# Recommendation tower on one core: one-hot chunks of two tables in one instruction of 512 columns, descriptor ring of 4 KB

## The chip, the core and the metric

The kernel runs on one core of a Trainium2 chip. The metric is the device time of one execution in microseconds; the median of the runs shown counts. The engines are TensorE (PE, with its weight loads PEld), VectorE (DVE), ScalarE (ACT), GpSimd (POOL) and SyncE (SP). Each runs its own instructions in order and they meet only through semaphores.

## What is computed

2048 samples each pick one row of 128 numbers out of each of 26 tables. The 26 rows are dotted with a dense row and with each other, and the results go through three layers (shapes, in the reference's words):

```python
e = jnp.stack([tbl_0[ids[:, 0]], tbl_1[ids[:, 1]], ..., tbl_25[ids[:, 25]]], axis=1)
sd = jnp.einsum('bfd,bd->bf', sparse_values, dense_features)
ss = jnp.einsum('bfd,bgd->bfg', sparse_values, sparse_values)
pairs = ss[:, iu, ju]
z = jnp.concatenate([dense_features, sd, pairs], axis=1)
h = jnp.concatenate([z, r_dense_features], axis=1)
h = jnp.maximum(h @ W_top1 + b_top1, 0.0)   # 607 x 512
h = jnp.maximum(h @ W_top2 + b_top2, 0.0)   # 512 x 256
y = h @ W_top3                               # 256 x 1
```

`sparse_values` is `e`. One table has 125,000 rows, seven have 12,500, ten 1,250, and eight 1,000.

## The kernel before

The batch is worked in eight **halves** (`NHALF`) of 256 samples, k = 0 to 7; a half has two **tiles** of 128 samples, t = 0 and 1. The rows of the 26 tables come in two ways.

**Gathered tables** (18, `GATHERED`). GpSimd issues one indirect DMA for each table and tile (line 359), so 36 a half and 288 in all. They land in `emb[:, t]`; a tile's next gathers need only the new index (`index_ready`), which VectorE copies (`stage`) when TensorE has transposed the tile before. TensorE transposes each gathered block (`turn`, line 408) into `turn_ps`, four tables to a group, the last group two (waiting on `gathered`), and ScalarE, or for two groups of tile 1 VectorE (`turn_copy`), copies the group into `embT`.

**Hot tables** (8 of 1,000 rows, `HOT`). They stay on chip, each as a high and a low part (`hot_hi`, `hot_lo`) in eight pieces of 125 rows. Their rows are looked up by matmul (`look_up`, line 389): for a table n VectorE makes a **unit** of one-hots, eight chunks of 125 partitions by 256 samples (`one_hot`, line 804: `is_equal` of the cast ids `ids_cast` with a column of `row_id`), and TensorE multiplies each chunk with the high and the low piece, 16 matmuls a table, 128 a half. There is room for `UNITS` = 3 units. Three units of the next half are made ahead during the later part of a half (`one_hot_ahead`, between copies of dots and after the two turn copies); the other five are made while TensorE looks up, each when the unit three back is read (`hot_done`). TensorE waits for each unit (`onehot_ready`).

A half of TensorE is then, in order (`half`): the look-ups of the 8 tables; the transposes of tile 0 with layer 2 of the half two back between them; the dots of tile 0 (`gram`, line 428); layer 3; the transposes of tile 1 with layer 1 of the half before between them; the dots of tile 1. VectorE's half: the low parts of h1 (`h1_lo_out`, named h_lo in the profile), the one-hots of the look-up, two dense copies (`dense_rows`), then the chunks ahead mixed with copies of dots, low parts and turn copies. The dots go to HBM (`spill`) and come back in another layout through SP's queue. SP also loads the ids, spread over the partitions, in two parts (`load_cast`): those of the units made ahead, and the others. In the first half VectorE also splits the tables and weights (`split`) as they land, and at the end a shorter path of its own finishes half 7.

GpSimd writes the descriptors of its gathers into a ring in SBUF, whose size the program sets when it is created.

Of the kernel before, what the change touches and what calls it, by code (L numbers as in the profile page):

```python
# [25 lines left out]
HALF, TILE, SPG = 256, 128, 4  # L26
# [18 lines left out]
M1, M2 = H1 // 128, H2 // 128  # L45
# [10 lines left out]
GB = JT // 4  # L56
UNITS = 3
HB = (NH + 1) // 2
# [55 lines left out]
def build(nc, ids_tiles, ids_hot, dense_t, tables, w1_dense, w1_pairs, b1, w2, b2, w3, spill, y):  # L114
# [4 lines left out]
    with ctx:  # L119
# [119 lines left out]
        def _(sp):  # L239
# [17 lines left out]
            def load_job(j):  # L257
# [16 lines left out]
            sp.dma_start(index[:, :, :], ids_tiles[:, 0:2, :]).then_inc(s_index, 16)  # L274
            sp.dma_start(ids_cast[:, 0:HALF], bass.AP(ids_hot.tensor, ids_hot.offset, [[0, 128], [1, HALF]]))\
              .then_inc(s_cast_first, 16)
            load_job(0)
            load_cast(0, 0, 1)
            load_job(1)
# [91 lines left out]
        def _(pe):  # L371
            def hot(k, n, first):

                b = n // 2
                if n % 2 == 0:
                    pe.wait_ge(hot_in, HB * k + b + 1)
                if k and n in (0, 2):
                    pe.wait_ge(dots_v, 2 * GB * k - 3 + n // 2)
                    pe.wait_ge(dots_a, 2 * GB * k - 3 + n // 2)
                if first:  # L380
                    pe.wait_ge(split_lo, n + 1)
                pe.wait_ge(onehot_ready, NH * k + n + 1)
                out = hot_ps[b % 2][:, (n % 2) * HALF:(n % 2 + 1) * HALF]
                look_up(out, hot_hi[:, n, :], hot_lo[:, n, :], n % UNITS).then_inc(hot_done, 1)
# [392 lines left out]
        def _(dve):  # L777
# [21 lines left out]

            def one_hot(n, chunks=range(HOT_CH)):  # L800

                ids = ids_cast[0:HOT_K, n * HALF:(n + 1) * HALF]
                for c in chunks:
                    out = nc.vector.tensor_scalar(onehot[0:HOT_K, n % UNITS, c, :], ids, row_id[0:HOT_K, c:c + 1], None,  # L804
                                                  ALU.is_equal)
                if c == HOT_CH - 1:
                    out.then_inc(onehot_ready, 1)

            def one_hot_again(k, n):
                dve.wait_ge(hot_done, NH * k + n - UNITS + 1)  # L810
                one_hot(n)

# [43 lines left out]
            def first_half():  # L856
                dense_rows(0)
                for n in range(UNITS, NH):
                    one_hot_again(0, n)
                    split(n)  # L860
# [10 lines left out]
                one_hot_ahead(4, 12)  # L871
# [9 lines left out]
                dots_out(0, 1, {}, {b: (16 + b, 1) for b in range(GB)})  # L881

            def half(k):
                q, p, last = k - 1, k - 2, k == NHALF - 1
                if p >= 0:
                    h1_lo_out(p, 0)
                    h1_lo_out(p, 1)
                one_hot_again(k, UNITS)
                if p >= 0:
                    h1_lo_out(p, 2)  # L890
                    h1_lo_out(p, 3)
                for n in range(UNITS + 1, NH):
                    one_hot_again(k, n)
                dense_rows(k)
                if not last:
                    dve.wait_ge(s_cast[0], 16 * (k + 2))
                    dve.wait_ge(hot_done, NH * (k + 1))
                    one_hot_ahead(0, 8)
                    stage_next(k, 0)
                    one_hot_ahead(8, 4)  # L900
                dots_out(k, 0, {3: lambda: pair_lo(q, 0), 5: lambda: pair_lo(q, 1)},
                         {} if last else {b: (12 + i, 1) for i, b in enumerate((0, 1, 6, 7))})
                if p >= 0:
# [5 lines left out]
                for g in range(GR):  # L909
                    if TURNS[GR + g] == "v":  # L910
                        turn_copy(dve, copy, k, 1, g)
                        if not last:
                            one_hot_ahead(*((16, 4) if g == 1 else (20, 4)))
                if not last:
# [12 lines left out]
            dve.wait_ge(s_rowid_f, 1)  # L927
            for n in range(UNITS):

                dve.wait_ge(s_cast_first if n == 0 else s_cast[0], 16)  # L930
                one_hot(n)
                split(n)
            dve.wait_ge(s_cast[1], 16)
# [88 lines left out]
```

## Time and profile before

| | us |
|---|---|
| median of 3 runs | 403.58 (403.39 to 403.71) |
| the profiled execution | 402.44 |
| its span, first to last instruction | 400.5 |
| TensorE busy | 360.1 (90%) |
| VectorE busy | 283.0 (71%) |
| GpSimd busy | 278.1 (69%) |
| ScalarE busy | 183.0 (46%) |

Times in the rows are microseconds from the start of the span unless they say ns. A busy share is an average over stages with different limits; what ends a stage is read from the chain of waits, from the waits of one line, and from the timeline, where an instruction that can't be told from its neighbours is merged with them ("x8").

### The profile page before, as it was taken

The numbers are of one execution on the slowest core, as the hardware profiler recorded it, in microseconds if no ns is written. First come the engines' busy times: TensorE is split into PE (matmuls) and PEld (weight loads), VectorE is DVE, ScalarE is ACT, GpSimd is POOL, SyncE is SP. The second block draws the span as 40 slices with busy tenths as digits, with TensorE's granted clock in tenths as the row PEclk, the third lists the DMA queues.
The fourth block names the chain that finished last, engine by engine and source line by source line (L and its number), as shares of the span: only waits on it lengthen the run. The fifth ranks groups of instructions, "written<-read, shape, count | busy, mean of one in ns | idle before, by whom it ended". The sixth has DMA issues, their size and how long they took to land.

```text
span 400.5 us, 8371 instructions
## 1 busy us (share of the span) xinstructions
PE 360.1 (90%) x3001; PEld 350.2 (87%) x3001; DVE 283.0 (71%) x909; ACT 183.0 (46%) x494; POOL 278.1 (69%) x295
## 2 busy tenths in 40 slices
PE   0766849989999999999999999999999999999897
PEld 0755839969998999899998999899998999899797
DVE  5997487979588757958588757959497857914343
ACT  2345524145542736245532736155523745164542
POOL 6777777777777777777777777777777777775000
PEclk9999687999999999999999999999999999999999
DMA  7995511642354133431353134331354135331000
GB/s 193 264 242 180 182 54 53 177 120 87 93 140 142 58 89 106 121 123 52 106 145 133 55 93 120 101 123 55 105 139 137 56 94 134 89 122 47 13 2 1
DMA packets 39654, 43.53 MB, mean 109 GB/s; under 512 B 26709, under 2 KB 31086, under 8 KB 39615
## 3 DMA queue, kind: packets, MB, share of 16 engines
q1 hardware_dynamic: 30399, 24.12, 21.0%
q0 software_dynamic: 9216, 18.89, 16.8%
q8 instruction: 24, 0.39, 0.4%
q14 instruction: 15, 0.12, 0.1%
HBM read 38.13 MB, written 4.85 MB: 107 GB/s over the span
## 4 chain that ended last, share of the span: by engine, by line
PE 59%; DVE 31%; ACT 4%; DMA 3%; issue 2%; SPq 1%; DVEq 0%
DVE onehot L804 26%; PE misc_ps L471 15%; PE hot_ps L428 14%; PE dots_ps L428 14%; PE turn_ps L408 7%; PE hot_ps L389 4%; DMA h<-tbl 3%; DVE h_lo L783 2%; PE misc_ps L524 2%; ACT h_hi L646 1%; DVE hot_lo L783 1%; ACT embT L646 1%; DMA pairs_all<-w_pairs 1%; ACT dots L646 1%; PE hot_ps L471 1%
## 5 line engine op out<-in xcount | busy, mean ns | idle before, releaser
L359 POOL DMA_INDIRECT emb<-tbl,index x288 | 277.3, 963 | 89.3 <-issue 86.6
L804 DVE TENSOR_SCALAR onehot<-ids_cast,row_id 125x256 fp32r<-125x256 int32 x512 | 161.7, 383 | 16.9 <-PE hot_ps L389 12.5
L389 PE MATMUL hot_ps<-onehot,hot_hi 125*128 125x256 f32 x512 | 129.2, 292 | 23.3 <-DVE hot_lo L783 16.9
L389 PE MATMUL hot_ps<-onehot,hot_lo 125*128 125x256 f32 x512 | 125.4, 284 | 0.0
L389 PEld LDWEIGHTS hot_ps<-onehot,hot_hi 125*128 125x128 f32 x512 | 98.7, 193 | 29.1 <-issue 18.8
L389 PEld LDWEIGHTS hot_ps<-onehot,hot_lo 125*128 125x128 f32 x512 | 98.9, 193 | 0.0
L646 ACT ACTIVATE embT<-hot_ps 128x256 f32<-128x256 f32 x64 | 28.1, 520 | 89.5 <-PE hot_ps L389 89.5
L428 PE MATMUL hot_ps<-embT 128*122 128x104 f32 x512 | 63.2, 278 | 4.3 <-ACT embT L646 3.6
L428 PEld LDWEIGHTS hot_ps<-embT 128*122 128x122 f32 x512 | 60.5, 196 | 5.2 <-issue 3.6
L779 DVE COPY dots<-hot_ps 32x104 f32<-32x104 f32 x128 | 32.8, 256 | 43.1 <-PE hot_ps L428 41.5
L428 PE MATMUL dots_ps<-embT 128*122 128x104 f32 x512 | 61.2, 273 | 0.0
L428 PEld LDWEIGHTS dots_ps<-embT 128*122 128x122 f32 x512 | 58.8, 191 | 0.0
L646 ACT ACTIVATE embT<-turn_ps 128x512 f32<-128x512 f32 (+1 forms) x64 | 39.4, 652 | 28.4 <-PE turn_ps L408 28.2
L408 PE MATMUL turn_ps<-ident,emb 128*128 128x128 f32 x288 | 40.8, 277 | 8.3 <-DVE embT L779 4.9
L646 ACT ACTIVATE dots<-hot_ps 32x104 f32<-32x104 f32 (+1 forms) x128 | 31.8, 249 | 33.1 <-PE hot_ps L428 31.7
L408 PEld LDWEIGHTS turn_ps<-ident,emb 128*128 128x128 f32 x288 | 32.9, 144 | 10.8 <-issue 10.7
L779 DVE COPY dots<-dots_ps 32x104 f32<-32x104 f32 x128 | 32.8, 256 | 12.6 <-PE dots_ps L428 11.0
L646 ACT ACTIVATE dots<-dots_ps 32x104 f32<-32x104 f32 (+1 forms) x128 | 31.8, 249 | 14.6 <-PE dots_ps L428 13.1
L471 PE MATMUL misc_ps<-pairs_lo,w1p_hi 128*128 128x256 f32 (+1 forms) x84 | 23.7, 282 | 0.0
L471 PE MATMUL misc_ps<-pairs_hi,w1p_hi 128*128 128x256 f32 (+1 forms) x84 | 23.7, 282 | 0.0
L471 PE MATMUL misc_ps<-pairs_hi,w1p_lo 128*128 128x256 f32 (+1 forms) x84 | 23.5, 280 | 0.0
L783 DVE TENSOR_TENSOR h_lo<-h,h_hi 128x256 fp32r<-128x256 f32 x32 | 12.3, 420 | 11.1 <-ACT h_hi L646 11.0
(111 smaller groups left out, 328.2 us busy)
## 6 DMA issues: line engine op xcount, KB each, us to landing
ids_cast<-ids_hot SPq DMA_DIRECT2D x9, 640.0 KB, 4.4
spill<-dots SPq DMA_DIRECT2D x28, 169.0 KB
emb<-tbl,index POOLq DMA_INDIRECT x288, 2.5
ids_cast<-ids_hot SPq DMA_DIRECT2D x8, 384.0 KB, 3.7
dots<-tbl SPq DMA_DIRECT2D x3, 448.0 KB
pairs_all<-tbl SPq DMA_DIRECT2D x3, 448.0 KB
dense<-dense_t SPq DMA_DIRECT2D x9, 128.0 KB
h<-tbl SPq DMA_DIRECT2D x2, 448.0 KB
```

The lines of the kernel that those rows point to most:

```text
L359: pool.indirect_dma_start(emb[:, t, n * D:(n + 1) * D], None, tables[table], bass.IndirectOffsetOnAxis(index[:, t, table:table + 1], 0)).t ...
L389: mm = nc.tensor.matmul(out, part[:, c * D:(c + 1) * D], onehot[0:HOT_K, unit, c, :], start=(c == 0 and part is high), stop=(c == HOT_CH - ...
L408: mm = nc.tensor.transpose(turn_ps[u % 2][:, m * 128:(m + 1) * 128], emb[:, t, n * D:(n + 1) * D], ident[:, :])
L428: mm = nc.tensor.matmul(out[:, :, 0:COLS], group.rearrange("d s r -> d (s r)")[:, 1:PACKED + 1], group[:, :, 0:COLS], start=True, stop=True)
L471: mm = nc.tensor.matmul(out, w, x, start=start and n == 0, stop=stop and n == len(terms) - 1)
L524: mm = nc.tensor.matmul(ps[:, a:a + 1], h2[:, c, a * 128:(a + 1) * 128], w3s[:, c:c + 1], start=(c == 0), stop=(c == M2 - 1))
L646: return nc.scalar.activation(out, in_, ACT.Copy)
L779: return nc.vector.tensor_copy(out, in_)
L783: return nc.vector.tensor_tensor(out, full, high, ALU.subtract)
L804: out = nc.vector.tensor_scalar(onehot[0:HOT_K, n % UNITS, c, :], ids, row_id[0:HOT_K, c:c + 1], None, ALU.is_equal)
```

## The change

One instruction now makes a chunk for two neighbouring tables: both units' ids, 512 columns, are compared with one column of `row_id`, and the result goes to two rows of `onehot`, 2048 elements apart. There is room for four units instead of three; four are made ahead, in 16 instructions, and two pairs while TensorE looks up. A pair waits until both units that it overwrites are read, and TensorE waits for pairs, at even tables. The places of the chunks ahead are set anew, and the h_lo of a half all come ahead of its look-up one-hots. The first cast takes the ids of two units. The ring is created with 4096 bytes a partition instead of the default.

```diff
-UNITS = 3
+UNITS = 4
...
-                pe.wait_ge(onehot_ready, NH * k + n + 1)
+                if n % 2 == 0:
+                    pe.wait_ge(onehot_ready, NH * k + n + 2)
...
-            def one_hot(n, chunks=range(HOT_CH)):
-
-                ids = ids_cast[0:HOT_K, n * HALF:(n + 1) * HALF]
+            def one_hot(b, chunks=range(HOT_CH)):
+
+                ids = ids_cast[0:HOT_K, 2 * b * HALF:(2 * b + 2) * HALF].rearrange("p (u n) -> p u n", u=2)
+                unit = 2 * b % UNITS
                 for c in chunks:
-                    out = nc.vector.tensor_scalar(onehot[0:HOT_K, n % UNITS, c, :], ids, row_id[0:HOT_K, c:c + 1], None,
-                                                  ALU.is_equal)
+                    out = nc.vector.tensor_scalar(onehot[0:HOT_K, unit:unit + 2, c, :], ids, row_id[0:HOT_K, c:c + 1],
+                                                  None, ALU.is_equal)
...
-            def one_hot_again(k, n):
-                dve.wait_ge(hot_done, NH * k + n - UNITS + 1)
-                one_hot(n)
+            def one_hot_again(k, b):
+                dve.wait_ge(hot_done, NH * k + 2 * b + 2 - UNITS)
+                one_hot(b)
...
-                    one_hot_ahead(0, 8)
+                    one_hot_ahead(0, 6)
                     stage_next(k, 0)
-                    one_hot_ahead(8, 4)
+                    one_hot_ahead(6, 2)
...
-    nc = _bacc.Bacc("TRN2", target_bir_lowering=False, num_devices=1)
+    nc = _bacc.Bacc("TRN2", target_bir_lowering=False, num_devices=1, dynamic_dma_scratch_size=4096)
```

The look-up part of a half from k = 2 on, on VectorE (onehot is a chunk, h_lo a low part of h1, embT<-dense a dense copy), before:

```order
L783 TENSOR_TENSOR h_lo<-h,h_hi 128x256 [waits h1_hi_ready]
L804 TENSOR_SCALAR onehot<-ids_cast,row_id 125x256 [waits hot_done]
L804 TENSOR_SCALAR onehot<-ids_cast,row_id 125x256 x7
L783 TENSOR_TENSOR h_lo<-h,h_hi 128x256 [waits h1_hi_ready] x2
L804 TENSOR_SCALAR onehot<-ids_cast,row_id 125x256 [waits hot_done]
L804 TENSOR_SCALAR onehot<-ids_cast,row_id 125x256 x7
```

and now:

```order
L784 TENSOR_TENSOR h_lo<-h,h_hi 128x256 [waits h1_hi_ready] x3
L806 TENSOR_SCALAR onehot<-ids_cast,row_id 125x2x256 [waits hot_done]
L806 TENSOR_SCALAR onehot<-ids_cast,row_id 125x2x256 x7
L806 TENSOR_SCALAR onehot<-ids_cast,row_id 125x2x256 [waits hot_done]
L806 TENSOR_SCALAR onehot<-ids_cast,row_id 125x2x256 x7
L780 COPY embT<-dense 128x128 [waits s_dense]
```

Five units, 40 chunks of 256 columns, stood in the look-up (the last three units follow the rows shown in the same form); now two pairs, 16 chunks of 512, stand there, and all of h_lo is ahead of them.

The chunks ahead on VectorE, behind the dense copies and around the turn copies of tile 1, before:

```order
L804 TENSOR_SCALAR onehot<-ids_cast,row_id 125x256 [waits hot_done,s_cast0]
L804 TENSOR_SCALAR onehot<-ids_cast,row_id 125x256 x7
L779 COPY index<-ids_sb 128x26 [waits turn_full]
L804 TENSOR_SCALAR onehot<-ids_cast,row_id 125x256 x4
...
L779 COPY embT<-turn_ps 128x128x4 [waits turn_full]
L804 TENSOR_SCALAR onehot<-ids_cast,row_id 125x256 x4
```

and now:

```order
L806 TENSOR_SCALAR onehot<-ids_cast,row_id 125x2x256 [waits hot_done,s_cast0]
L806 TENSOR_SCALAR onehot<-ids_cast,row_id 125x2x256 x5
L780 COPY index<-ids_sb 128x26 [waits turn_full]
L806 TENSOR_SCALAR onehot<-ids_cast,row_id 125x2x256 x2
...
L780 COPY embT<-turn_ps 128x128x4 [waits turn_full]
L806 TENSOR_SCALAR onehot<-ids_cast,row_id 125x2x256 x3
```

The bursts keep their places: 8 chunks became 6 of twice the width, 4 became 2, each 4 behind a turn copy became 3, and of the four single chunks between copies of dots two are left. GpSimd's instructions are the same in both kernels.

## Rows read from the trace of the kernel before

**Rows 1.** Page, costliest groups: line, engine, tiles, count | busy us, mean ns | idle before.
```profile
L359 POOL DMA_INDIRECT emb<-tbl,index x288 | 277.3, 963 | 89.3 <-issue 86.6
L804 DVE TENSOR_SCALAR onehot<-ids_cast,row_id 125x256 fp32r<-125x256 int32 x512 | 161.7, 383 | 16.9 <-PE hot_ps L389 12.5
```

**Rows 2.** Chain that ended last, look-up of half 5 and end of half 6's: start, us, what.
```profile
247.42 2.30 DVE onehot L804 x8
...
250.39 9.95 DVE onehot L804 x32
260.38 2.18 PE hot_ps L389 x16
...
304.96 2.18 PE hot_ps L389 x16
```

**Rows 3.** Line 389 between 245 and 263 us: durations, first and last start, waits.
```profile
L389 PE MATMUL hot_ps<-onehot,hot_hi x64: 278/283/386, 245.1 to 262.2; 125*128 125x256 f32 x64
...
  DVE onehot L804: 1.9, 5
```

**Rows 4.** Line 359, the gathers: ns min/median/max, first and last start; waits; landing.
```profile
L359 POOL DMA_INDIRECT emb<-tbl,index x288: 940/944/1969, 3.4 to 367.2; - x144
...
  DVE index L779: 0.9, 3
...
DMA to landing us min/median/max: 2.4/2.5/7.7
```

**Rows 5.** Timeline of GpSimd: last gather of tile 1 in halves 0, 1, 6, 7.
```profile
50.15 0.94 POOL L359 DMA_INDIRECT emb<-tbl,index  x1 [0.30 <-issue]
...
95.73 0.94 POOL L359 DMA_INDIRECT emb<-tbl,index  x1 [0.30 <-issue]
...
322.04 0.94 POOL L359 DMA_INDIRECT emb<-tbl,index  x1 [0.30 <-issue]
...
367.21 0.94 POOL L359 DMA_INDIRECT emb<-tbl,index  x1 [0.30 <-issue]
```

**Rows 6.** Timeline of TensorE: last transposes of tile 1 (halves 1, 6, 7), two layer matmuls.
```profile
101.80 0.38 PE L408 MATMUL turn_ps<-ident,emb 128*128 128x128 f32 x2
...
323.10 0.28 PE L471 MATMUL misc_ps<-dense_hi,w1d_lo 128*128 128x256 f32 x1
323.22 0.28 PE L471 MATMUL misc_ps<-dense_lo,w1d_hi 128*128 128x256 f32 x1
...
324.47 0.44 PE L408 MATMUL turn_ps<-ident,emb 128*128 128x128 f32 x2
...
376.18 0.38 PE L408 MATMUL turn_ps<-ident,emb 128*128 128x128 f32 x2
```

**Rows 7.** Timeline, narrow windows: VectorE instructions and the gathers that start beside them.
```profile
260.42 0.28 DVE L779 COPY embT<-dense 128x128 f32<-128x128 f32 x1
...
260.51 0.99 POOL L359 DMA_INDIRECT emb<-tbl,index  x1 [0.30 <-issue]
...
262.94 0.35 DVE L804 TENSOR_SCALAR onehot<-ids_cast,row_id 125x256 fp32r<-125x256 int32 x1
...
262.94 0.87 DVE L804 TENSOR_SCALAR onehot<-ids_cast,row_id 125x256 fp32r<-125x256 int32 x3
...
263.06 1.05 POOL L359 DMA_INDIRECT emb<-tbl,index  x1 [0.30 <-issue]
...
256.76 0.34 DVE L804 TENSOR_SCALAR onehot<-ids_cast,row_id 125x256 fp32r<-125x256 int32 x1
...
256.77 0.94 POOL L359 DMA_INDIRECT emb<-tbl,index  x1 [0.30 <-issue]
...
257.29 0.55 DVE L804 TENSOR_SCALAR onehot<-ids_cast,row_id 125x256 fp32r<-125x256 int32 x1
```

**Rows 8.** Groups by line and shape, VectorE: count | busy us, mean ns | idle before.
```profile
L783 DVE TENSOR_TENSOR h_lo<-h,h_hi 128x256 fp32r<-128x256 f32 x32 | 12.3, 420 | 11.1 <-ACT h_hi L646 11.0
L783 DVE TENSOR_TENSOR pairs_lo<-pairs_all,pairs_hi 128x512 fp32r<-128x512 f32 x7 | 4.8, 693 | 0.2
```

More of the change, by code:

```diff
@@ L274, in _ @@
             sp.dma_start(index[:, :, :], ids_tiles[:, 0:2, :]).then_inc(s_index, 16)
-            sp.dma_start(ids_cast[:, 0:HALF], bass.AP(ids_hot.tensor, ids_hot.offset, [[0, 128], [1, HALF]]))\
+            sp.dma_start(ids_cast[:, 0:2 * HALF], bass.AP(ids_hot.tensor, ids_hot.offset, [[0, 128], [1, 2 * HALF]]))\
               .then_inc(s_cast_first, 16)
             load_job(0)
-            load_cast(0, 0, 1)
+            load_cast(0, 0, 2)
             load_job(1)
@@ L798, in stage_next @@
                 stage(t, 2 * k + t + 2)
-            def one_hot(n, chunks=range(HOT_CH)):
-                ids = ids_cast[0:HOT_K, n * HALF:(n + 1) * HALF]
+            def one_hot(b, chunks=range(HOT_CH)):
+                ids = ids_cast[0:HOT_K, 2 * b * HALF:(2 * b + 2) * HALF].rearrange("p (u n) -> p u n", u=2)
+                unit = 2 * b % UNITS
                 for c in chunks:
-                    out = nc.vector.tensor_scalar(onehot[0:HOT_K, n % UNITS, c, :], ids, row_id[0:HOT_K, c:c + 1], None,
-                                                  ALU.is_equal)
+                    out = nc.vector.tensor_scalar(onehot[0:HOT_K, unit:unit + 2, c, :], ids, row_id[0:HOT_K, c:c + 1],
+                                                  None, ALU.is_equal)
                 if c == HOT_CH - 1:
-                    out.then_inc(onehot_ready, 1)
-            def one_hot_again(k, n):
-                dve.wait_ge(hot_done, NH * k + n - UNITS + 1)
-                one_hot(n)
+                    out.then_inc(onehot_ready, 2)
+            def one_hot_again(k, b):
+                dve.wait_ge(hot_done, NH * k + 2 * b + 2 - UNITS)
+                one_hot(b)
             def dense_rows(k):
@@ L857, in first_half @@
                 dense_rows(0)
-                for n in range(UNITS, NH):
-                    one_hot_again(0, n)
-                    split(n)
+                for b in range(UNITS // 2, HB):
+                    one_hot_again(0, b)
+                    split(2 * b)
+                    split(2 * b + 1)
                 split(TJ)
@@ L870, in first_half @@
                 nc.vector.tensor_tensor(v[:, 0:H1], v[:, 0:H1], v[:, H1:2 * H1], ALU.add).then_inc(s_fold, 1)
-                one_hot_ahead(4, 12)
+                one_hot_ahead(4, 8)
                 for g in range(GR):
@@ L880, in first_half @@
                 nc.vector.memset(feats[:, 2, :], 0.0).then_inc(feats_clear, 1)
-                dots_out(0, 1, {}, {b: (16 + b, 1) for b in range(GB)})
+                dots_out(0, 1, {}, {b: (8 + b, 1) for b in range(4, GB)})
             def half(k):
@@ L885, in half @@
                 if p >= 0:
[L886 to L893, printed above, removed]
+                    for i in range(M1):
+                        h1_lo_out(p, i)
+                for b in range(UNITS // 2, HB):
+                    one_hot_again(k, b)
                 dense_rows(k)
@@ L897, in half @@
                     dve.wait_ge(hot_done, NH * (k + 1))
-                    one_hot_ahead(0, 8)
+                    one_hot_ahead(0, 6)
                     stage_next(k, 0)
-                    one_hot_ahead(8, 4)
+                    one_hot_ahead(6, 2)
                 dots_out(k, 0, {3: lambda: pair_lo(q, 0), 5: lambda: pair_lo(q, 1)},
-                         {} if last else {b: (12 + i, 1) for i, b in enumerate((0, 1, 6, 7))})
+                         {} if last else {0: (8, 1), 7: (9, 1)})
                 if p >= 0:
@@ L912, in half @@
                         if not last:
-                            one_hot_ahead(*((16, 4) if g == 1 else (20, 4)))
+                            one_hot_ahead(*((10, 3) if g == 1 else (13, 3)))
                 if not last:
@@ L927, in _ @@
             dve.wait_ge(s_rowid_f, 1)
[L928 to L932, printed above, removed]
+            for b in range(UNITS // 2):
+                dve.wait_ge(s_cast_first if b == 0 else s_cast[0], 16)
+                one_hot(b)
+                split(2 * b)
+                split(2 * b + 1)
             dve.wait_ge(s_cast[1], 16)
```

## The prediction

> **What bounds the kernel now.** I read the page's costliest groups first [rows 1]: GpSimd (POOL) issues 288 gathers, 0.963 us each, with 86.6 us of "issue" between them; VectorE (DVE) makes 512 one-hot chunks, 161.7 us busy. Both hide behind a TensorE that is 90% busy, so shares settle nothing. The chain of waits of one half-batch [rows 2] shows what the change aims at: from 247.42 to 260.34 the chain lies on VectorE, 40 one-hot chunks in 2.30 and 9.95 us with two h_lo between them, and only then on the last look-up (2.18 us). The look-up matmuls of that half start at 245.1, the last pair at 262.2, and the next matmul could start at 262.4 [rows 3]. Matmuls of 256 columns follow each other every 0.12 us (323.10, 323.22 in [rows 6]), so the stage's 128 need 15.3 us; it takes 17.3 us, and 1.9 us of that are five waits for one-hots [rows 3].
>
> The chain hides a second bound. The gathers run from 3.4 to 367.2 us and wait for an index only three times, 0.9 us in all [rows 4]: GpSimd is never held up by the other engines' progress, it just issues. Undisturbed, one gather takes 0.944 us plus 0.30, that is one every 1.247 us [rows 4, 5]; 36 of them, one half, need 44.9 us. TensorE's half is shorter: the same place of the chain comes at 260.38 and 304.96 [rows 2], 44.6 us apart. So the gathers lose ground. For the second tile of half 1 the last gather was issued at 95.73, landed some 2.5 us later (98.2) and was transposed at 101.80: 3.6 us to spare. For half 6 it was issued at 322.04, landed at about 324.5, and its transposes ran at 324.47 [rows 5, 6]: nothing to spare. Over those six halves, from 50.15 to 322.04, 216 gathers took 271.9 us, 2.5 us more than 216 x 1.247, or 0.42 us a half [rows 5]. Whatever TensorE gains ahead of 324.47 is therefore worth nothing by itself; it only waits there. What counts is when the 252nd gather lands, and the 76.0 us behind it.
>
> **The port.** Where do the 0.42 us come from? A gather that starts while VectorE is inside certain instructions is longer by what is left of them [rows 7]. A dense copy of 128 columns starts at 260.42, the gather at 260.51 takes 0.99 instead of 0.94: the copy held it for 0.14 us from its start. A chunk of 256 columns starts at 262.94, the gather at 263.06 takes 1.05: held for 0.22. But for the first, the other long gathers of the timeline start under such a chunk or copy, or under a tensor-tensor. In the other direction, the chunk that starts at 257.29, half a microsecond into the gather of 256.77, takes 0.55 instead of 0.34. In an unbroken stream the two fall into step: four chunks to one gather, one chunk in four stalled by 0.2 us, each gather at 0.94. A chunk at 256.76, only 0.01 ahead of its gather, costs it nothing.
>
> That is the rule of the Trainium skill's page "SBUF — State Buffer", section "SBUF: two separate sides": GpSimd and a VectorE instruction in a two-port mode share one pair of ports, and whichever comes first has it for its whole instruction. The rows agree, except that a gather asks only near its start and once in the middle. Taken alone the rule would let every gather beside a stream of longer chunks wait half of a hold, 0.18 us, ten times a half, and the time would come to about 411.
>
> **The change, part by part.**
> *Chunks of 512 columns.* Three chunks in a row take 0.87 us [rows 7], 0.26 us from start to start. A plain tensor-tensor goes from 420 to 693 ns between 256 and 512 columns [rows 8], 1.05 ns a column, at which 256 columns alone would be 0.27 us: so the one-hots stream faster than that. Between the 128-column copy and the 256-column chunk the hold grows by 0.08 us, about half of 1.05 ns a column. I take 0.133 us for 256 further columns: a chunk of 512 every 0.395 us, holding the port for 0.35. The bounds are 0.26 (nothing added) and 0.53 (1.05 ns a column). Two old chunks cost 0.52, so VectorE saves 0.13 us for each of 256 new chunks, 33 us, nearly all of it beside waits.
> *Look-up stage.* Four units are ready ahead, so TensorE runs 64 matmuls, 7.7 us, without a wait. VectorE may start the third pair once two units are read (3.9 us) and needs 8 x 0.395 = 3.2 us, with a stall or two 3.6; the same for the fourth. A pair costs TensorE 3.84 us, so TensorE is no longer held: 17.3 becomes 15.4, a gain of 1.9 us in each of seven halves. The four h_lo, now ahead of the chunks, are done within those 3.9 us.
> *More ahead.* 16 chunks of 512 instead of 24 of 256: 6.3 us against 6.3. They stand between copies of dots and behind the two turn copies, where VectorE waits for TensorE; no cost.
> *Casts.* The first cast is 256 KB instead of 128 KB and the first half starts a little later or earlier; that ends before 324.47 and costs nothing.
> *Ring of 4 KB.* A gather lands 2.4 to 7.7 us after its issue [rows 4], so two or three, at most six, are under way. The long gathers have a VectorE instruction over their start, as said, so I see no price of the ring; bounds zero and the rival below.
> *Gathers.* This is the term that decides. A new chunk blocks a gather that starts 0.04 to 0.35 us after it. Over all phases of a stream with one chunk each 0.395 us that is 0.31 x 0.31 / 2 / 0.395 = 0.12 us a gather. The step of four to one is gone: three chunks make 1.19 us, too little for a gather's 1.247, and a fourth straddles the next one. A half streams 32 x 0.395 = 12.6 us, ten gathers, 1.2 us. Two things add: 0.2 of the 0.42 us that other instructions cause, and bursts in bad phase. A chunk stalled in the gather's middle goes on 0.72 us after the gather's start; the chunk behind it starts at 1.11, 0.13 ahead of the next gather, and costs it 0.22; five bursts a half could each do that. So from 1.0 (streams alone, kindly placed) to 2.4 us a half; I take the middle, 1.7, since nothing in the rows favours either end. Against 0.42 that is 1.28 us a half more, six halves: 7.7 us (3.5 to 11.9).
>
> *The sum.* The 252nd gather comes 7.7 us later; from there to the end 76.0 us remain, less 1.9 for the last look-up stage. In the last half the gathers are no bound: the final one, issued at 367.21 and landed at 369.7, is transposed at 376.18 [rows 5, 6], 6.5 us to spare, of which 1.9 and some 0.7 go. Span 400.5 + 7.7 - 1.9 = 406.3. The profiled execution took 402.44 around its span of 400.5, the median 403.58; I add the difference of 5.8 to the median: **409.4**, slower by 1.4%. With 1.0 us a half it is 405.2, with 2.4 it is 413.6.
>
> **The rivals.**
> *Gathers keep their pace.* The step of one gather and its chunks finds a new form without loss. Then the 324.47 stays and only the last half gains: 403.58 - 1.9 = 401.7. For it: the step exists now. Against it: 3 x 0.395 and a stall of 0.2 is 1.39, not 1.247. It turns the sign where a half's loss stays below 0.42 + 1.9/6 = 0.74 us.
> *One column per 1.05 ns.* If the two-row destination ends the faster streaming, a chunk takes 0.53 us, but holds no port. The gathers lose only the other 0.2 us a half, 1.3 us earlier at the 252nd; a pair of units needs 4.2 us against 3.84, the stage gains 0.9: 403.58 - 2.2 = 401.4. Against it: the dense copies write strided rows and show the short hold.
> *The ring is too short.* If each refill of a quarter of the ring must wait for landings, a gather waits some 1.6 us (2.5 less 0.94) now and then; every fourth gather would cost 63 x 1.6 = 101 us. For it: fewer gathers fit. Against it: at most six are under way.
> By the skill's page "DMA: Bandwidth & Descriptors", section "The descriptor swizzle", with nine 16-byte descriptors an engine, 4 KB holds an estimated 28 gathers; nine refills at 1.6 us would make 14 us. No row shows the depth.
> *Nothing moves.* The losses come to 0.6 to 0.9 us a half and cancel the 1.9.
>
> **How the numbers follow.** Slower through the port: 0.72, of which 0.06 beyond 413. Ring: 0.04, slower. Gathers keep pace: 0.10, one column per 1.05 ns: 0.08, both faster. Nothing moves: 0.06. About 0.2%, 0.8 us, is what a measurement here can tell from no change. Faster 0.18, same 0.06, slower 0.76. The range takes the port's case, "nothing moves" and the pace-keeping rival at 401.7: from 401.6 to 413.0, which leaves out some 0.18.
>
> **What would show it.** One-hot chunks 0.39 to 0.40 us apart where nothing stalls them; no TensorE wait for one-hots in the look-up, which takes 15.4 us; gathers of 1.05 to 1.25 us beside streams, and 216 of them in some 279 us instead of 271.9; TensorE waiting for gathers ahead of the second tile's last transposes from about half 2 on; the chain on DMA or GpSimd there. Wrong it is if the gathers stay at 0.94 beside the streams, if a chunk takes 0.5 us or more, or if gathers are long where VectorE is idle.

## The result and the profile after

The changed kernel takes **424.10 us** (median of 4 runs, 421.89 to 424.88), the kernel before, run beside it, 403.64: a ratio of 1.050, with a 95% interval from 1.046 to 1.054. The forecast was 409.4 with a range up to 413.0. The sign was right; the size was out by more than three to one (5.8 us forecast, 20.5 measured). The profiled execution took 423.61 us, its span is 421.6.

The page's costliest groups after, columns as in [rows 1]:

```profile
L359 POOL DMA_INDIRECT emb<-tbl,index x288 | 300.7, 1044 | 89.4 <-issue 85.9
...
L806 DVE TENSOR_SCALAR onehot<-ids_cast,row_id 125x512 fp32r<-125x512 int32 x256 | 110.7, 494 | 40.1 <-PE hot_ps L390 36.2
```

VectorE saves 51 us on the one-hots (161.7 to 110.7). GpSimd's 288 gathers cost 23.4 us more (277.3 to 300.7). The waits of TensorE say which of the two counts (line waited for: total us, times, longest):

```profile
PE turn_ps L409 <- DMA emb<-tbl,index: 33.3, 12, 5.0
PE hot_ps L390 <- DVE hot_lo L784: 15.5, 4, 10.4
```

No row is left for TensorE waiting on one-hots. In its place TensorE waits for gathered rows twelve times, 33.3 us in all; the kernel before has no such wait. The chain that ended last, from half 5 on, shows both (start, us, what):

```profile
309.71 15.36 PE hot_ps L390 x128
...
342.38 0.94 POOL emb L359
343.33 0.30 issue
343.63 3.32 DMA emb<-tbl,index
346.96 0.04 issue
347.00 0.69 PE turn_ps L409 x2
```

All 128 look-up matmuls of half 6 run as one piece, 15.36 us, where [rows 2] had VectorE's one-hots. Then the chain goes over to GpSimd and ends on the landing of the last gather of tile 1. The timeline of GpSimd, the last gather of tile 1 in halves 0, 6 and 7 (rows of before: [rows 5]):

```profile
58.94 0.95 POOL L359 DMA_INDIRECT emb<-tbl,index  x1 [0.30 <-issue]
...
343.63 0.94 POOL L359 DMA_INDIRECT emb<-tbl,index  x1 [0.30 <-issue]
...
390.72 0.95 POOL L359 DMA_INDIRECT emb<-tbl,index  x1 [0.30 <-issue]
```

These rows carry the account. At the end of half 0 GpSimd is already **8.8 us** late (58.94 against 50.15). At the end of half 6 it is 21.6 us late (343.63 against 322.04), so halves 1 to 6 add **12.8 us**: 216 gathers took 284.7 us instead of 271.9, which is 15.3 over 216 x 1.247, or 2.55 a half against 0.42. The transposes behind that gather start at 347.00, in [rows 6] at 324.47: 22.5 later, the last 0.9 because this gather's rows came 3.3 us after its start and not 2.4 (why is not shown). From there to the end it is 74.6 us against 76.0. Span: 400.5 + 8.8 + 12.8 + 0.9 - 1.4 = 421.6.

How a gather loses its time is seen in two narrow windows. First half 6, VectorE and then GpSimd:

```profile
313.60 3.26 DVE L806 TENSOR_SCALAR onehot<-ids_cast,row_id 125x512 fp32r<-125x512 int32 x8 [1.08 <-PE hot_ps L390]
```

```profile
313.89 1.10 POOL L359 DMA_INDIRECT emb<-tbl,index  x1 [0.30 <-issue]
315.30 1.68 POOL L359 DMA_INDIRECT emb<-tbl,index  x1 [0.30 <-issue]
317.28 0.94 POOL L359 DMA_INDIRECT emb<-tbl,index  x1 [0.30 <-issue]
```

Eight wide chunks run from 313.60 to 316.86; one takes 0.48, so they start (3.26 - 0.48) / 7 = 0.397 us apart and the eighth starts at 316.38. If each holds the port for 0.35 us, the prediction's estimate, the last hold ends at 316.73. The gather of 315.30 ends at 316.98, a quarter of a microsecond behind the last hold, though it started 1.4 us ahead of that: it came through only when the stream broke. Now half 0, where two splits of the hot tables (hot_lo) follow the chunks:

```profile
27.46 3.25 DVE L806 TENSOR_SCALAR onehot<-ids_cast,row_id 125x512 fp32r<-125x512 int32 x8
30.63 1.22 DVE L784 TENSOR_TENSOR hot_lo<-dots,hot_hi 125x1024 fp32r<-125x1024 f32 x1
31.76 1.22 DVE L784 TENSOR_TENSOR hot_lo<-pairs_all,hot_hi 125x1024 fp32r<-125x1024 f32 x1
```

```profile
28.76 1.28 POOL L359 DMA_INDIRECT emb<-tbl,index  x1 [0.30 <-issue]
30.34 3.45 POOL L359 DMA_INDIRECT emb<-tbl,index  x1 [0.31 <-issue]
```

The gather of 30.34 starts under the last chunk (30.23), loses the port to the split of 30.63 and again to that of 31.76, and ends at 33.79: it lost 2.5 us in one go.

### The profile page after: what moved, and what is told of

Its sections match the earlier page's. It is cut to its first block, busy times and chain, and to the rows that moved or that the text cites. A ratio compares the mean times of both kernels' runs of the same rounds, so it can differ in the third digit from the quotient of the medians.

```text
span 421.6 us, 8111 instructions
## 1 busy us (share of the span) xinstructions
PE 364.5 (86%) x3001; PEld 357.2 (85%) x3001; DVE 234.3 (56%) x653; ACT 183.3 (43%) x494; POOL 301.5 (71%) x295
## 4 chain that ended last, share of the span: by engine, by line
PE 54%; POOL 30%; issue 10%; DMA 4%; ACT 1%; DVE 1%; POOLq 0%
POOL emb L359 30%; PE hot_ps L390 22%; PE misc_ps L472 10%; PE hot_ps L429 7%; PE dots_ps L429 7%; PE turn_ps L409 5%; DMA emb<-tbl,index 4%; PE hot_ps L472 1%; PE turn_ps L472 1%; PE dots_ps L472 1%; PE misc_ps L525 1%; ACT embT L647 0%; DMA index<-ids_tiles 0%; PE misc_ps L450 0%; DVE index L780 0%
## 5 line engine op out<-in xcount | busy, mean ns | idle before, releaser
L359 POOL DMA_INDIRECT emb<-tbl,index x288 | 300.7, 1044 | 89.4 <-issue 85.9
L806 DVE TENSOR_SCALAR onehot<-ids_cast,row_id 125x512 fp32r<-125x512 int32 x256 | 110.7, 494 | 40.1 <-PE hot_ps L390 36.2
L390 PEld LDWEIGHTS hot_ps<-onehot,hot_hi 125*128 125x128 f32 x512 | 100.6, 197 | 16.1 <-issue 13.6
L390 PEld LDWEIGHTS hot_ps<-onehot,hot_lo 125*128 125x128 f32 x512 | 100.8, 197 | 0.0
L409 PE MATMUL turn_ps<-ident,emb 128*128 128x128 f32 x288 | 45.6, 293 | 35.0 <-DMA emb<-tbl,index 33.3
L429 PE MATMUL hot_ps<-embT 128*122 128x104 f32 x512 | 61.5, 274 | 2.0 <-ACT embT L647 1.3
L780 DVE COPY embT<-turn_ps 128x512 f32<-128x512 f32 x16 | 11.6, 724 | 33.4 <-PE turn_ps L409 33.3
L685 ACT ACTIVATE h<-misc_ps,b1s 128x256 f32<-128x256 f32 x28 | 11.7, 470 | 38.9 <-PE misc_ps L472 38.8
L472 PE MATMUL misc_ps<-pairs_hi,w1p_hi 128*128 128x256 f32 (+1 forms) x84 | 25.9, 308 | 0.0
L472 PE MATMUL misc_ps<-pairs_hi,w1p_lo 128*128 128x256 f32 (+1 forms) x84 | 25.7, 306 | 0.0
```

Of the source, the lines that this page charges most:

```text
L359: pool.indirect_dma_start(emb[:, t, n * D:(n + 1) * D], None, tables[table], bass.IndirectOffsetOnAxis(index[:, t, table:table + 1], 0)).t ...
L390: mm = nc.tensor.matmul(out, part[:, c * D:(c + 1) * D], onehot[0:HOT_K, unit, c, :], start=(c == 0 and part is high), stop=(c == HOT_CH - ...
L409: mm = nc.tensor.transpose(turn_ps[u % 2][:, m * 128:(m + 1) * 128], emb[:, t, n * D:(n + 1) * D], ident[:, :])
L429: mm = nc.tensor.matmul(out[:, :, 0:COLS], group.rearrange("d s r -> d (s r)")[:, 1:PACKED + 1], group[:, :, 0:COLS], start=True, stop=True)
L472: mm = nc.tensor.matmul(out, w, x, start=start and n == 0, stop=stop and n == len(terms) - 1)
L685: out = nc.scalar.activation(h1[:, m * HALF:(m + 1) * HALF], misc_ps[(LAYER1 + i) % 2][:, m % 2 * HALF:(m % 2 + 1) * HALF], ACT.Relu, bias ...
```

## Experiments

The table is worked out from all gathers of each profile: the sum of their durations less 0.944 us each, by half. It is what the gathers lost.

```
                    half 0    1    2    3    4    5    6    7   median us
before                 3.1  0.6  0.5  0.4  0.1  0.4  0.1  0.2   403.6
after                 11.7  2.6  2.3  2.9  2.2  2.5  2.5  2.1   424.1
ring                   1.6  0.7  0.2  0.4  0.5  0.4  0.4  0.3   403.1
narrow                 2.8  0.2  0.3  0.9  0.7  0.4  0.2  0.5   409.0
first                  1.6  4.4  2.9  2.3  2.8  2.2  2.4  1.9   416.9
gap                    7.0  2.2  2.6  2.5  1.9  2.3  2.4  1.9   416.4
unit4                  2.5  0.2  0.4  0.2  0.2  0.4  0.4  0.4   400.6
first_only             9.0  0.2  0.9  0.6  0.9  0.8  0.6  0.3   409.3
wide_ahead             1.7  3.1  1.2  0.9  0.9  1.2  1.6  0.2   407.3
wide_look              2.4  2.4  2.1  2.3  1.8  2.0  2.1  1.7   411.8
```

**The ring alone (ring).** The kernel before with the ring of 4 KB.

```diff
-    nc = _bacc.Bacc("TRN2", target_bir_lowering=False, num_devices=1)
+    nc = _bacc.Bacc("TRN2", target_bir_lowering=False, num_devices=1, dynamic_dma_scratch_size=4096)
```

> The kernel before with nothing changed but the ring of 4 KB. Port theory (the long gathers come from VectorE instructions that hold the shared port): 403.6 us, gathers 0.963 us on average, 252nd gather issued at about 322. Ring theory (a quarter of the ring makes GpSimd wait): gathers get longer whatever VectorE does, well over 410 us; if the ring is all of the loss, 424.

Measured: 403.07 us against 402.97, ratio 1.0016 [0.9992, 1.0040]; the gathers' mean is 0.959 us. No price of the ring can be seen, so that rival is out, and with it the 14 us worked out in the prediction from the Trainium skill's page "DMA: Bandwidth & Descriptors", section "The descriptor swizzle".

**Narrow chunks in the changed order (narrow).** Pairs, waits and places of the changed kernel, but each chunk of 512 columns as two of 256.

```diff
                 for c in chunks:
-                    out = nc.vector.tensor_scalar(onehot[0:HOT_K, unit:unit + 2, c, :], ids, ...)
+                    for u in range(2):
+                        ids = ids_cast[0:HOT_K, (2 * b + u) * HALF:(2 * b + u + 1) * HALF]
+                        out = nc.vector.tensor_scalar(onehot[0:HOT_K, unit + u, c, :], ids, ...)
```

> The changed kernel with each instruction of 512 columns made as two of 256 (pairs, four units, order, waits and ring unchanged). Port theory: from half 1 on the gathers fall back into step with four chunks, 45.3 us for 36 of them instead of 47.5, which takes back some 13 us of the 20; the two table splits in a row in the first half stay and with them most of its 9 us, so 408 to 413 us. Ring theory or a cost of the pairs' order: stays near 424. Look-up: VectorE needs 16 x 0.31 = 5.0 us for a pair against TensorE's 3.84, so waits for one-hots come back.

Measured: 409.02 us, ratio 1.0136 [1.0107, 1.0164]. The gathers are back at 0.965 us; the last of half 6 ends at 323.4, as before (323.0). Even half 0 loses only 2.8 us, although the splits still come two in a row, so it is the width, not the splits' order by itself, that made 11.7. The transposes behind that gather run only at 333.1, 8 us after its rows landed (324.9), so the gathers no longer set the time. What is left of the loss is another wait, by the waits of TensorE (the same wait in the kernel before: 6.3 us, 20 times):

```profile
PE hot_ps L390 <- DVE onehot L807: 15.7, 14, 1.4
```

TensorE waits for pairs, and a narrow pair takes VectorE longer than TensorE has between two pairs. The time is where it was expected, for a reason that was not: I had thought that half 0 would still lose several microseconds. The two parts of the change lean on each other: pairs with narrow chunks cost some 6 us (409.0 against 403.0 beside it; no run takes the order of this kernel from that), and wide chunks cost the gathers.

**The first half as before (first).** The changed kernel with the first half's own one-hots at 256 columns, unit by unit, a split behind each (the first two pairs, made ahead of the rows shown, in the same way).

```diff
-                for b in range(UNITS // 2, HB):
-                    one_hot_again(0, b)
-                    split(2 * b)
-                    split(2 * b + 1)
+                for n in range(UNITS, NH):
+                    dve.wait_ge(hot_done, n - UNITS + 1)
+                    one_unit(n)
+                    split(n)
```

> The changed kernel with the first half's one-hots made as before: 256 columns, one table at a time, a table's split behind each. Port theory: gathers of the first half lose about 3 us instead of 12, the later halves are as in the changed kernel, so the 252nd gather comes 8 to 9 us earlier: 415 to 416 us. If the first half's loss is made good later (slack before the bound takes over): no change from 424.

Measured: 416.87 us, ratio 1.0351 [1.0320, 1.0382]: 7.2 us less than the changed kernel, for a change that ends 50 us into the run. Half 0 loses 1.6 us instead of 11.7, half 1 loses more (4.4 instead of 2.6), the others as in the changed kernel. GpSimd now reaches half 1 at 49.9 us, so the wide chunks made ahead from 53.1 on meet half 1's gathers; in the changed kernel they met the last of half 0.

**The port by itself (port).** Twelve gathers beside an unbroken stream of one kind of VectorE instruction, eight streams in turn.

```diff
+SEGMENTS = [("none", 0), ("ts", 128), ("ts", 256), ("ts", 384), ("ts", 512), ("ts", 768), ("ts", 1024), ("tt", 512)]
+                    pool.indirect_dma_start(emb[:, n * D:(n + 1) * D], None, tables[table], ...)
+                        out = nc.vector.tensor_scalar(wide[0:HOT_K, done % 8, 0:w or 16], ids_cast[0:HOT_K, 0:w or 16],
+                                                      row_id[0:HOT_K, 0:1], None, ALU.is_equal)
```

> No part of the model: only the port. Eight stretches of 12 gathers each beside a stream of VectorE instructions: none, is_equal chunks of 128, 256, 384, 512, 768 and 1024 columns, tensor-tensor of 512. Port theory, from holds of 0.145 + 0.00058 us a column over 128 and steps of 0.13 + 0.00052 us a column: 0.94 us a gather with none, about 0.94 to 1.0 at 128 and 256, 1.1 to 1.3 at 384 and 512, 1.3 to 1.8 at 768 and 1024, over 1.3 beside tensor-tensor. If chunks do not hold the port, 0.94 throughout.

The timeline of GpSimd, some gathers beside 256, 384, 512 and 768 columns:

```profile
49.38 0.94 POOL L163 DMA_INDIRECT emb<-tbl,index  x1 [0.30 <-issue]
...
73.63 1.02 POOL L163 DMA_INDIRECT emb<-tbl,index  x1 [0.30 <-issue]
...
94.30 1.31 POOL L163 DMA_INDIRECT emb<-tbl,index  x1 [6.43 <-DVE mark L197]
95.92 18.30 POOL L163 DMA_INDIRECT emb<-tbl,index  x1 [0.30 <-issue]
114.52 0.94 POOL L163 DMA_INDIRECT emb<-tbl,index  x1 [0.30 <-issue]
...
132.14 0.94 POOL L163 DMA_INDIRECT emb<-tbl,index  x1 [0.30 <-issue]
```

Beside 256 columns the gathers keep 0.944 us and VectorE pays: its chunks come 0.262 us apart, 0.31 on the mean. Beside 384 (0.330 apart) every gather takes 1.02 and one comes each 1.32 us, which is four chunks. Beside 512 the second gather does not come through at all until the stream ends, **18.3 us**, and VectorE never stalls (0.396 apart from first to last). Beside 768 gathers are back at 0.944, and so they are beside the tensor-tensor; beside 1024 they take 1.02. My theory had only 128 and 256 columns right: it wanted 1.1 to 1.3 us at 384 and 512, 1.3 to 1.8 at 768 and 1024 and over 1.3 beside the tensor-tensor. The rival, 0.944 throughout, is out by 384, 512 and 1024. So it is not half a hold at random: gather and stream fall into step, in a way that depends on the width, and at 512 columns VectorE wins every time.

**A longer opening between wide chunks (gap).**

```diff
                     out = nc.vector.tensor_scalar(onehot[0:HOT_K, unit:unit + 2, c, :], ids, ...)
+                    if c < HOT_CH - 1:
+                        nc.vector.memset(gap[:, gaps[0]:gaps[0] + 1], 0.0)
+                        gaps[0] += 1
```

> The changed kernel with one more VectorE instruction, a memset of one element, behind each wide chunk but the last of a call. My theory (the port is lost a second and third time because the next wide chunk starts 0.05 us behind the hold of the one before): with a longer opening between two chunks a gather is held once at most, the gathers' mean falls from 1.04 to below 1.01 us and the time to 412 to 418 us. Rival (it is the length of one hold that costs, and the opening doesn't matter): gathers at 1.04 us or more, 423 to 427 us, since the stream lasts longer.

Measured: 416.44 us, ratio 1.0323 [1.0295, 1.0351]. The time is where my theory had it, but the gathers' mean is 1.023 us, not below 1.01, so the theory holds only in part. GpSimd ends half 0 4.8 us earlier than in the changed kernel, and there its losses fall from 11.7 to 7.0. In halves 1 to 6 it gains 1.0 us in all. The timeline of GpSimd in half 6's look-up shows why:

```profile
307.26 1.02 POOL L360 DMA_INDIRECT emb<-tbl,index  x1 [0.30 <-issue]
308.58 1.32 POOL L360 DMA_INDIRECT emb<-tbl,index  x1 [0.30 <-issue]
310.21 0.95 POOL L360 DMA_INDIRECT emb<-tbl,index  x1 [0.30 <-issue]
311.46 1.06 POOL L360 DMA_INDIRECT emb<-tbl,index  x1 [0.30 <-issue]
312.83 1.32 POOL L360 DMA_INDIRECT emb<-tbl,index  x1 [0.30 <-issue]
```

No gather takes 1.68 any more, but those of 1.32 are held all the same. They are held twice: the first starts 0.09 us behind the start of a chunk (308.49) and ends at 309.90, 0.25 behind the hold of a later one (309.30 + 0.35), just as the gathers that were shut out ended 0.25 behind a hold. Being shut out for the whole stream is one cause; being held once at the start and once more later is another, and it stays.

**Four units without wide chunks (unit4).** The kernel before with room for four units, 32 chunks of 256 made ahead, and the ring (the edit in part; the first half's chunks ahead grow alike).

```diff
-UNITS = 3
+UNITS = 4
-                            one_hot_ahead(*((16, 4) if g == 1 else (20, 4)))
+                            one_hot_ahead(*((16, 8) if g == 1 else (24, 8)))
```

> The kernel before with two of the change's three parts: buffers for four units instead of three (and so 32 chunks made in the half ahead instead of 24) and the ring of 4 KB; every one-hot chunk keeps 256 columns and TensorE waits unit by unit. My theory (the width of a chunk alone costs the gathers): gathers stay at some 0.96 us, the last transposes of half 6 end within 1 us of the kernel before, and only the last look-up is shorter, 17.3 to some 15.4 us: 401.5 to 402.5 us, a ratio of 0.995 to 0.998. Rival (eight more chunks ahead of the half, among the copies, hold the gathers too): 404 to 406 us. Rival (TensorE is held at the last two units all the same): 403.5 us, no change.

Measured: **400.63 us**, ratio 0.9944 [0.9924, 0.9964], the fastest of all, 0.6% faster than the kernel before and a little below what I had expected (401.5 to 402.5). Line 389 between 240 and 265 us, the look-up of half 5, and the last gather and the last transposes of half 6:

```profile
L389 PE MATMUL hot_ps<-onehot,hot_hi x64: 279/283/363, 242.9 to 258.1; 125*128 125x256 f32 x64
```

```profile
321.12 0.94 POOL L359 DMA_INDIRECT emb<-tbl,index  x1 [0.30 <-issue]
```

```profile
324.32 0.38 PE L408 MATMUL turn_ps<-ident,emb 128*128 128x128 f32 x2
```

The look-up takes 15.4 us without a wait, which is all that the wide chunks were to bring there, while the last gather of half 6 is issued at 321.12 and its transposes stay within 0.2 us of [rows 6]. So the shorter look-ups of halves 1 to 6 bring next to nothing here either. It is half 5's last gather that holds TensorE in this execution: it waits 1.2 us for these rows, and what follows runs with no wait above 0.12 us up to 324.32 (half 6's last rows landed at 323.7). The chain in unit4, and the same layer matmuls in the kernel before:

```profile
279.53 0.69 PE turn_ps L408 x2
280.22 4.65 PE misc_ps L471 x24
```

```profile
280.21 2.84 PE misc_ps L471 x24
```

Behind the wait the 24 layer matmuls take 1.8 us longer; the mean granted clock from 280 to 285 us is 0.59, against 1.00 in the kernel before. From 324.32 to the end of the span (398.5) it is 74.2 us against 76.0: the last half gains 1.8 us, nearly all of the 2.0 by which the span is shorter.

**The port by itself, other streams (port2).** As port, with these streams; "mix" is one chunk of 512 and two of 256 by turns, "gap" a memset of one element behind each chunk.

```diff
-SEGMENTS = [("none", 0), ("ts", 128), ("ts", 256), ("ts", 384), ("ts", 512), ("ts", 768), ("ts", 1024), ("tt", 512)]
+SEGMENTS = [("ts", 512), ("ts", 448), ("ts", 640), ("mix", 512), ("gap", 512), ("ts", 512), ("ts", 768)]
```

> Not the model: 12 gathers beside each of seven streams of VectorE instructions, by themselves: chunks of 512, 448 and 640 columns; one of 512 and two of 256 by turns; 512 with a memset of one element behind each; 512 again; 768. My theory (a gather needs an opening between two holds, and keeps its pace where a whole number of chunks and a stall fit in 1.247 us): 448 columns (some 0.36 us each, three of them 1.09 and a stall of 0.16): 0.944 us a gather; 640 (0.46 each, two and a stall of 0.32): 0.944; 512, 256, 256 by turns (0.92 and a stall): 0.944; 512 with an opening: no gather above 1.4 us; 512 again: some gather held for several microseconds or until the stream ends; 768: 0.944. Rival (every chunk of more than 256 columns costs a gather half its hold at random): 448: 1.08, 640: 1.15, by turns 1.05, with an opening 1.1, and none held for longer than 0.4 us.

GpSimd's timeline beside 512, 448, 640, mix and gap:

```profile
9.82 1.23 POOL L164 DMA_INDIRECT emb<-tbl,index  x1 [0.30 <-issue]
11.35 16.72 POOL L164 DMA_INDIRECT emb<-tbl,index  x1 [0.30 <-issue]
28.37 0.94 POOL L164 DMA_INDIRECT emb<-tbl,index  x1 [0.30 <-issue]
...
44.25 18.55 POOL L164 DMA_INDIRECT emb<-tbl,index  x1 [0.30 <-issue]
...
80.64 18.20 POOL L164 DMA_INDIRECT emb<-tbl,index  x1 [0.30 <-issue]
...
117.25 1.02 POOL L164 DMA_INDIRECT emb<-tbl,index  x1 [0.30 <-issue]
118.57 0.94 POOL L164 DMA_INDIRECT emb<-tbl,index  x1 [0.31 <-issue]
...
142.73 0.98 POOL L164 DMA_INDIRECT emb<-tbl,index  x1 [0.30 <-issue]
```

The end of the first stream on VectorE:

```profile
25.88 2.07 DVE L194 TENSOR_SCALAR wide<-ids_cast,row_id 125x512 fp32r<-125x512 int32 x5
```

The stream's last chunk starts at 27.47 (25.88 + 2.07 - 0.48) and its hold of 0.35 ends at 27.82; the gather of 11.35 ends at 28.07, again a quarter of a microsecond later. At 512 the gather is shut out a second time, and so it is at 448 (18.6 us) and 640 (18.2), where I had expected 0.944: the rule "a whole number of chunks and a stall fit in 1.247" is wrong there. The rival, no gather held beyond 0.4 us, is wrong in all three. An opening behind each chunk (0.98 each) and narrow chunks in between (1.02, 1.02, 0.94, where I had expected 0.944 throughout) do end it; 512 again shut a gather out for 16.7 us and 768 kept 0.944, as expected. Why 448 to 640 shut a gather out while 384 and 768 don't stays open.

**Wide chunks in one place at a time (first_only, wide_ahead, wide_look).** All three have four units and the ring, and like unit4 narrow chunks unit by unit where the width isn't named. The edit that all share is a second function for narrow units; each uses `one_hot` (512 columns) in one place only: the first half's look-up with its splits by twos, the chunks made in the half ahead, or the look-ups from half 1 on. All three keep the changed kernel's order (all of h_lo ahead of the look-up, the places of the chunks ahead), which unit4 does not have; no run has that order alone.

```diff
+            def one_unit(n, chunks=range(HOT_CH)):
+                ids = ids_cast[0:HOT_K, n * HALF:(n + 1) * HALF]
+                for c in chunks:
+                    out = nc.vector.tensor_scalar(onehot[0:HOT_K, n % UNITS, c, :], ids, row_id[0:HOT_K, c:c + 1], None, ...)
+                if c == HOT_CH - 1:
+                    out.then_inc(onehot_ready, 1)
```

> Chunks of 512 columns in the first half's look-up alone, made and split by pairs as in the changed kernel; every later chunk has 256 columns and TensorE waits for it unit by unit; four units, ring of 4 KB. The kernel with four units and no wide chunk took 400.6. My theory (the first half's gathers lose some 9 us beside wide chunks and splits, and GpSimd never makes them good): its gathers lose 11 to 12 us in the first half, 0.2 to 0.6 in each later one, and the time is 407 to 410 us. Rival (the step of the prediction: what the first half loses costs nothing by the end): 400 to 402 us.

> Chunks of 512 columns only where they are made in the half ahead (16 in a half); the look-up's own four units and the whole first half have 256 columns and TensorE waits unit by unit; four units, ring of 4 KB. My theory (a gather is held wherever it starts inside the hold of a wide chunk, and longer in an unbroken stream): gathers lose 0.8 to 1.2 us in each half against 0.3 without wide chunks, and the time is 403.5 to 407 us. Rival (only the look-up's streams cost): 400 to 402 us.

> Chunks of 512 columns only in the look-up (pairs 3 and 4, 16 chunks in a half from the second half on); those made in the half ahead and the whole first half have 256 columns; four units, ring of 4 KB. My theory: the two streams of eight hold four or five gathers, one of them until the stream breaks, 1.5 to 2.0 us in each half; 407 to 411 us. Together with the wide chunks ahead the extra times over 400.6 should come to the 16.2 us that all wide chunks but the first half's cost (416.9). Rival (it is the chunks ahead, among the copies, that cost): 401 to 404 us.

Measured: first_only 409.30 us, ratio 1.0142 [1.0097, 1.0188]; wide_ahead 407.25, 1.0086 [1.0046, 1.0126], 0.25 above what I had expected at most; wide_look 411.84, 1.0201 [1.0150, 1.0253], 0.8 above. All three rivals (no cost in that place) fall. By the table the losses were partly off too: half 0 of first_only loses 9.0 us, not 11 to 12, and its later halves up to 0.9, not 0.6; wide_ahead runs from 0.9 to 3.1 in halves 0 to 6, not 0.8 to 1.2; wide_look from 1.7 to 2.4, not 1.5 to 2.0. Over unit4 they cost 8.7, 6.6 and 11.2 us, and the last gather of half 6 starts 8.7, 6.1 and 10.8 us later than unit4's: the time follows the gathers. The last two come to 17.8 against the 16.2 of "first", which has both; all three come to 26.5 against the 23.5 of the changed kernel. So the costs nearly add, 1.6 and 3.0 us too high. A cost of some 1.5 us of the order, which all these kernels have and unit4 has not, would make just that, and the narrow halves 1 to 6 of first_only lose 3.9 us against unit4's 1.7; but this is not shown by itself. GpSimd's timeline in wide_look, half 6's look-up:

```profile
303.82 1.28 POOL L359 DMA_INDIRECT emb<-tbl,index  x1 [0.30 <-issue]
305.40 1.19 POOL L359 DMA_INDIRECT emb<-tbl,index  x1 [0.30 <-issue]
306.90 1.25 POOL L359 DMA_INDIRECT emb<-tbl,index  x1 [0.30 <-issue]
308.45 1.67 POOL L359 DMA_INDIRECT emb<-tbl,index  x1 [0.30 <-issue]
310.43 0.95 POOL L359 DMA_INDIRECT emb<-tbl,index  x1 [0.30 <-issue]
```

Four gathers in a row lose 0.34, 0.25, 0.31 and 0.73 us; the last of them is the one shut out until the stream broke. All four start 0.11 to 0.14 us behind the start of a chunk (the chunks start at 303.71, 305.29, 306.76 and 308.34), so none gets the kind phase on which an average over phases counts. By the sizes seen so far this is no chance: a gather that is held late ends 0.25 us behind the hold, and the next one starts 0.30 later; 0.35 + 0.25 + 0.30 = 0.90 us, an estimate, is two steps of 0.396 and 0.11 more, again under the start of a chunk.

## Why the prediction was right in sign and wrong in size

**What bounds the kernel: right.** The gathers were the second bound with nothing to spare at 324.47 [rows 5, 6]. In the kernel before the rows of the 252nd gather landed at 324.43, 0.04 us ahead of their transposes. The gain of the shorter look-ups of halves 1 to 6 went into waits: 33.3 us of waiting for gathers is about the 22.5 us by which half 6's last transposes came later and six look-ups' 1.9.

**Chunks and look-up: right.** Chunks start 0.397 us apart (0.395 said). No wait for one-hots is left and the look-up takes 15.4 us, as said. The last half gives 1.4 us in the changed kernel and 1.8 in unit4, where 1.9 was said; in the changed kernel TensorE has waited 3.1 us up to 343.76, and from there to 348 us the mean granted clock is 0.60.

**The ring: right**, at nothing.

**"Casts": wrong, the first step that failed.** The prediction let the first half end "before 324.47" and "costs nothing". It looked at when the casts land and not at GpSimd, which gathers through the first half too and has no idle time in which to make anything good. By the prediction's own argument (216 gathers late are late at 324.47) the first 36 had to be counted. They were 8.8 us late at the end of half 0 in the changed kernel; undoing the first half gave back 7.2 us (first), doing it alone cost 8.7 (first_only, where GpSimd ends half 0 6.5 us later than in unit4 and loses the rest in later halves). TensorE waited for gathers from half 0 on and not from about half 2.

**"Gathers", 1.7 us a half: the mechanism right, the size wrong.** Measured is 2.55 a half (12.8 us more in six halves, not 7.7), outside the bounds of 1.0 to 2.4. Not the number of gathers was off: in halves 1 to 6 of the changed kernel 50 gathers beside wide chunks exceed 0.944 by more than 0.02 us, 8.3 a half, and by the prediction's ten gathers and its 0.31 in 0.395 it is 7.8. Their loss was: together 14.1 us, 0.28 each, where the 0.12, an average over held and free gathers, means half of 0.31 for a held one, 0.16. Three things were left out of it, and they stand in the experiments' rows: phases are not spread, a held gather ends where the next one is held again (wide_look); a gather can be held twice, at its start and later (gap); and it can lose the port to the next chunk again and again while a stream lasts (port, port2). The kernel's streams are eight chunks long, so from half 1 on the last of these costs 0.7 us at most, once a half in halves 3, 5, 6 and 7; in an unbroken stream it was 17.4 (port).

The terms close the sum. It gave a span of 406.3, and 421.6 was measured, 15.3 more: 8.8 of that is half 0, 5.1 the gathers of halves 1 to 6 (12.8 for 7.7), 0.9 the late landing at the end of half 6, and 0.5 the last half's smaller gain.

The rule that the prediction drew from the Trainium skill's page "SBUF — State Buffer", section "SBUF: two separate sides", the port held for a whole instruction by whoever comes first, gave about 411, nearer than my own sum and still 13 us short. On the hold itself the runs agree with it. But the first to come does not stay first in line: the gather of 95.92 in port was there 18 us, while every chunk that VectorE started later ran ahead of it without a stall. The same section warns that GpSimd can't write descriptors while a two-port instruction runs; in port a gather did not get through between two of them either.

**The rivals.** "Gathers keep their pace" and "one column per 1.05 ns" are out by the rows above, "Nothing moves" by the result. Yet the first of them is what unit4 does with narrow chunks, and its time (401.7) lies close to unit4's 400.6.

**The range.** It ended at 413.0 because the largest loss a half was taken from one hold in bad phase, and because the first half was not in it at all. (The terms of that largest loss, 1.2, 0.2 and five times 0.22, add to 2.5 and not to 2.4; with it the time would have been 414.2, still 10 us short.)

## What to carry to other kernels

Where GpSimd issues gathers without a pause, add up what each VectorE instruction does to them from the first microsecond of the program on: time lost there is not made good, however early it is lost; here only what half 7 loses costs nothing, as its last rows land 3.9 us before TensorE uses them. An instruction that is cheaper for VectorE (here 0.40 us for two of 0.26) can be the dearer one for the kernel, so try first whether a deeper buffer gives the same freedom: four units with chunks of the old width gave the whole gain of the look-up and cost the gathers nothing (unit4 in the table). The Trainium skill's page "VectorE: DVE Perf Modes", section "The TRN2 errata — SBUF-src ops pay a fixed extra latency per instruction", advises tiles of at least 512 elements; for VectorE alone the rows agree (a pair of chunks saves 0.13 us), for this kernel the width, with the pairs that it asks for, costs 5.9% (424.1 against unit4's 400.6).

## What the runs showed of the hardware

A gather beside back-to-back compares of 448, 512 or 640 columns stood for 16.7 to 18.6 us, until the stream ended, in each of five such streams; beside 128, 256, 384, 768 and 1024 columns none did. Which of the two engines gives way turns with the width: at 256 columns VectorE's step grows from 0.262 to 0.31 us on the mean and at 768 from 0.531 to 0.60, while the gathers stay at 0.944; at 512 VectorE's stays at 0.396; at 384 and 1024 VectorE keeps its step as well and each gather takes 1.02.

TensorE's granted clock fell where it waited for gathers. The windows of the changed kernel (us, busy of PE, PEld, DVE, ACT and POOL with counts, granted clock, DMA share, GB/s):

```profile
280.00:290.00 10.00, 9.88 (x92) 9.70 (x90) 6.75 (x23) 7.42 (x23) 7.56 (x9) 1.00 0.33 107
290.00:300.00 10.00, 7.02 (x48) 6.79 (x49) 4.90 (x11) 2.02 (x5) 7.72 (x8) 0.83 0.20 54
```

In the second window TensorE is busy for 7.0 of 10 us, waiting for half 5's last gathers, and the mean granted clock is 0.83, so a part of it ran at the lower of the two levels, 1.2 GHz; in the kernel before the stretch from 280 to 300 us has 1.00. That adds to the price of a wait, 1.8 us in unit4, but little at the end of the changed kernel: from 345 us on the mean is 0.98.
